# Attention's value products in two column halves, and expert weights turned and widened to channels by tokens

## The diff under test

Value products take two query tiles at a time, with the values (128 keys x 64 channels) as stationary operand: even key tiles go to the left half of the array's columns, odd ones to the right, so the result lies as channels by tokens in two partial sums in the partitions 0 to 63 and 64 to 127 ("sides"). A product with a fixed 0/1 matrix (`same`) joins the sides. They run once a pair is turned, ahead of the transposes of the next tile. ScalarE copies the turned chunks 0 and 2, VectorE 1 and 3.

The gate weights are divided by the softmax sums, turned (`turn_weights`), split, and widened by products with a 0/1 matrix (`pick`) to 64 equal rows per expert; VectorE multiplies these with the joined sides, ScalarE rounds, GpSimd makes the rest. A unit is a pair of tiles and half of the experts. The first two units are widened at the end of the attention block.

```diff
...
-    attn = tile(s, "attn", [P, TILES, EHD])
-    mix = tile(s, "mix", [P, 2, EXPERTS, EHD])
-    mixed = sem("mix_ready")
-
-    def spread(pool, i):
-        pool.tensor_tensor(mix[:, i % 2, :, :],
-                           attn[:, i, :].unsqueeze(1).broadcast_to([P, EXPERTS, EHD]),
-                           rw[:, i, :].unsqueeze(2).broadcast_to([P, EXPERTS, EHD]), ALU.mult).then_inc(mixed, 1)
+    sides = tile(s, "sides", [P, SEQ])
+    rw2 = tile(s, "rw2", [P, TILES, P])
+    pick = tile(s, "pick", [P, EXPERTS * EHD // P, P], F32R)
+    same = tile(s, "same", [P, P])
+    mix = tile(s, "mix", [P, 2, 4, 2 * P])
...
+    pairs = [range(i, min(i + 2, tiles)) for i in range(0, tiles, 2)]
+    units = [(a, h) for a in range(len(pairs)) for h in range(2)]
...
+    def turn_weights(pe, q, at):
+        pe.wait_ge(rn, q + 1)
+        if q:
+            pe.wait_ge(wl, q)
+        for i in groups[q]:
+            last = pe.transpose(bank(at)[:, (i % 4) * P:(i % 4 + 1) * P], rw2[:, i, :], ident[:, :])
+        last.then_inc(wm, 1)
+
+    def join_sides(pe, q, at):
+        pe.wait_ge(ou, groups[q].stop // 2 + groups[q].stop % 2)
+        if q:
+            pe.wait_ge(ac, q)
+        pe.matmul(bank(at)[:, 0:P * len(groups[q])], same[:, :], sides[:, quad_cols(q)], start=True, stop=True).then_inc(aj, 1)
+
+    def widen_weights(pe, u):
+        a, h = units[u]
+        pe.wait_ge(wl, a // 2 + 1)
+        if u >= 2:
+            pe.wait_ge(mw, u - 1)
+        for k in range(4):
+            last = pe.matmul(wide(u)[:, k, :], pick[:, 4 * h + k, :], rwT[:, cols(u)], start=True, stop=True)
+        last.then_inc(ww, 1)
+
+    def weights_high(act, q, at):
+        act.wait_ge(wm, q + 1)
+        act.activation(rwT[:, quad_cols(q)], bank(at)[:, 0:P * len(groups[q])], ACT.Copy).then_inc(wh, 1)
+
+    def weights_low(dve, q, at):
+        low = slice(2 * EXPERTS, 4 * EXPERTS)
+        dve.wait_ge(wh, q + 1)
+        dve.tensor_tensor(rwT[low, quad_cols(q)], bank(at)[low, 0:P * len(groups[q])], rwT[low, quad_cols(q)].bitcast(F32),
+                          ALU.subtract).then_inc(wl, 1)
+
+    def keep_joined(act, q, at):
+        act.wait_ge(aj, q + 1)
+        act.activation(sides[:, quad_cols(q)], bank(at)[:, 0:P * len(groups[q])], ACT.Copy).then_inc(ac, 1)
+
+    def weigh_values(dve, u):
+        at = cols(u)
+        dve.wait_ge(ac, units[u][0] // 2 + 1)
+        dve.wait_ge(ww, u + 1)
+        if u >= 2:
+            dve.wait_ge(ml, u - 1)
+        dve.tensor_tensor(mix[:, u % 2, :, 0:at.stop - at.start], wide(u),
+                          sides[:, at].unsqueeze(1).broadcast_to([P, 4, at.stop - at.start]), ALU.mult).then_inc(mw, 1)
+
+    def round_high(act, u):
+        width = cols(u).stop - cols(u).start
+        act.wait_ge(mw, u + 1)
+        if u >= 3:
+            act.wait_ge(po, through(u - 3))
+        act.activation(mix_hi[u % 3][:, :, 0:width], mix[:, u % 2, :, 0:width], ACT.Copy).then_inc(mh, 1)
+
+    def rest(pool, u):
+        width = cols(u).stop - cols(u).start
+        pool.wait_ge(mh, u + 1)
+        pool.tensor_tensor(mix_lo[u % 3][:, :, 0:width], mix[:, u % 2, :, 0:width], mix_hi[u % 3][:, :, 0:width].bitcast(F32),
+                           ALU.subtract).then_inc(ml, 1)
...
+                pool.memset(pick[:, :, :].bitcast(F32), 0.0).then_inc(pz, 1)
+                pool.memset(sides[:, 0:P], 0.0)
+                pool.memset(rw2[:, :, :], 0.0)
+                pool.tensor_tensor(same[:, :].rearrange("p (h d) -> p h d", h=2), ident[:, 0:EHD].unsqueeze(1).broadcast_to([P, 2, EHD]),
+                                   ident[:, EHD:P].unsqueeze(1).broadcast_to([P, 2, EHD]), ALU.add)
...
+                    if i in (6, 7):
+                        act.wait_ge(pz, 1)
+                        rows = slice(2 * EXPERTS * (i - 6), 2 * EXPERTS * (i - 6) + EXPERTS)
+                        act.activation(pick[rows, :, :].rearrange("r k (j d) -> r (k j) d", j=2),
+                                       ident[rows, rows].unsqueeze(2).broadcast_to([EXPERTS, EXPERTS, EHD]), ACT.Copy)
...
-        probT = tile(g, "probT", [P, 2, CHUNK])
+        probT = [tile(g, "probT", [P, TILES - 2 + 2 * p, 2, P]) for p in range(2)]
...
+        def both_copied(engine, n):
+            engine.wait_ge(tc_act, copies(True, n))
+            if copies(False, n):
+                engine.wait_ge(tc_dve, copies(False, n))
+
+        def place(engine, n):
+            if chunks[n][0] >= 4:
+                engine.wait_ge(pv, chunks[n][0] // 2 - 1)
...
-                def values(n):
-                    i, c, keys = chunks[n]
-                    copied(pe, n)
-                    if c == 0 and i >= 2:
-                        pe.wait_ge(ou, i - 1)
-                    for j in range(keys // P):
-                        a = c * (CHUNK // P) + j
-                        last = pe.matmul(bank(6 + i % 2)[:, 0:P], probT[:, n % 2, j * P:(j + 1) * P],
-                                         v[:, a, :], start=(a == 0), stop=(a == i))
+                def values(p):
+                    pair = pairs[p]
+                    both_copied(pe, first[pair.stop] - 1)
+                    if p >= 2:
+                        pe.wait_ge(ou, p - 1)
+                    rows = probT[(p + len(pairs)) % 2]
+                    for a in range(pair.stop):
+                        side = EHD * (a % 2)
+                        lead = 0 if a <= pair.start else 1
+                        last = pe.matmul(bank(6 + p % 2)[side:side + EHD, lead * P:len(pair) * P], v[:, a, :],
+                                         rows[:, a, lead:len(pair), :], start=(a < 2), stop=(a >= pair.stop - 2),
+                                         tile_position=(0, side), skip_group_check=True)
                     last.then_inc(pv, 1)
 
                 scores(0)
                 for i in range(tiles):
                     if i + 1 < tiles:
                         scores(i + 1)
+                    if i and i % 2 == 0:
+                        values(i // 2 - 1)
                     for n in range(first[i], first[i + 1]):
                         _, c, keys = chunks[n]
                         pe.wait_ge(pr, n + 1)
@@ -1130,9 +1247,14 @@
                             last = pe.transpose(bank(4 + n % 2)[:, j * P:(j + 1) * P], prob[i % 2][:, a:a + P],
                                                 ident[:, :])
                         last.then_inc(tr, 1)
-                        if n:
-                            values(n - 1)
-                values(len(chunks) - 1)
+                    if i == 5:
+                        turn_weights(pe, 0, 2)
+                        join_sides(pe, 0, 3)
+                pe.wait_ge(mr, tiles)
+                widen_weights(pe, 0)
+                pe.wait_ge(ac, 1)
+                widen_weights(pe, 1)
+                values(len(pairs) - 1)
...
-                def result(i):
-                    dve.wait_ge(pr, first[i + 1])
-                    dve.reduce_sum(dsum[:, i:i + 1], den[:, i, 0:first[i + 1] - first[i]], axis=AX.X)
+                def keep_values(p):
+                    pair = pairs[p]
+                    dve.wait_ge(pv, p + 1)
+                    source = bank(6 + p % 2)
+                    if p == 0:
+                        dve.tensor_copy(sides[0:EHD, 0:2 * P], source[0:EHD, 0:2 * P])
+                        dve.tensor_copy(sides[EHD:P, P:2 * P], source[EHD:P, P:2 * P]).then_inc(ou, 1)
+                    else:
+                        dve.tensor_copy(sides[:, pair.start * P:pair.stop * P], source[:, 0:len(pair) * P]).then_inc(ou, 1)
+
+                def normalize(q):
+                    w = slice(groups[q].start, groups[q].stop)
+                    dve.wait_ge(pr, first[groups[q].stop])
+                    dve.reduce_sum(dsum[:, w], den[:, w, 0:q + 1], axis=AX.X)
                     dve.drain()
-                    dve.reciprocal(dsum[:, i:i + 1], dsum[:, i:i + 1])
+                    dve.reciprocal(dsum[:, w], dsum[:, w])
                     dve.drain()
-                    dve.wait_ge(pv, first[i + 1])
-                    dve.tensor_scalar(attn[:, i, :], bank(6 + i % 2)[:, 0:EHD], dsum[:, i:i + 1], None, ALU.mult)\
-                       .then_inc(ou, 1)
+                    for twice in range(2):
+                        last = dve.tensor_tensor(rw2[:, w, 2 * EXPERTS * twice:2 * EXPERTS * twice + EXPERTS], rw[:, w, :],
+                                                 dsum[:, w].unsqueeze(2).broadcast_to([P, len(groups[q]), EXPERTS]), ALU.mult)
+                    last.then_inc(rn, 1)
 
                 maximum(0)
                 for i in range(tiles):
                     if i + 1 < tiles:
                         maximum(i + 1)
-                    if i:
-                        result(i - 1)
-                    for n in range(first[i] + 1, first[i + 1]):
-                        keys = chunks[n][2]
-                        dve.wait_ge(tr, n + 1)
-                        if n >= 2:
```

(269 more changed lines are left out.)

14 lines of the change are left out of this document (7 added, 7 removed).

## The computation

```python
q = jnp.einsum('bte,bted->btd', rw, jnp.einsum('btc,ecd->bted', hidden_states, q_proj))
k = ...
v = ...
scores = jnp.einsum('bqd,bkd->bqk', q, k) * scale
scores = jnp.where(causal, scores, -jnp.inf)
attn = jnp.einsum('bqk,bkd->bqd', jax.nn.softmax(scores, axis=-1), v)
mixed = attn[:, :, None, :] * rw[..., None]
return jnp.einsum('bted,edc->btc', mixed, o_proj)
```

## The kernel as it stood

| what | value |
|---|---|
| time, median of 3 runs | 778.68 us (775.95 to 779.09) |
| the profiled execution | 775.53 us, span 773.7 us |
| spans of cores 0, 2, 4, 6 (10 tiles) | 734.3, 732.9, 736.4, 734.1 us |
| spans of cores 1, 3, 5, 7 (16 tiles) | 772.0, 772.1, 770.0, 773.7 us |
| busy in the span, core 7 | TensorE 86%, VectorE 73%, ScalarE 54%, GpSimd 45% |
| attention, core 7 | about 270 to 346 us |
| turning and projection, core 7 | about 347 to 411 us |

### Its profile

How to read it: one execution, slowest core, us unless ns; L and a number is a source line. 1 busy time by engine, 2 the same in 40 slices (tenths; PEclk the granted TensorE clock), 3 DMA queues, 4 the chain that set the end, 5 groups by cost and what they waited for, 6 DMA issues and landing times. The chain is left out here.

```text
span 773.7 us, 11175 instructions; the slowest of 8 cores (732.9 to 773.7 us)
## 1 busy us (share of the span) xinstructions
PE 663.3 (86%) x3936; PEld 494.8 (64%) x3936; DVE 563.3 (73%) x1118; ACT 419.8 (54%) x724; POOL 346.7 (45%) x232
## 2 busy tenths in 40 slices
PE   4969888999999789999998758938968789889885
PEld 1656676788888578989995443413422578777754
DVE  1885677767776646755564877997998489999934
ACT  2854342232222145432333568887899599999920
POOL 3420462012010010005630648766779679999920
PEclk9989987999999969999999867978979889999998
DMA  5524403000000000000002000000000111211221
GB/s 127 165 74 146 163 1 88 0 1 1 0 1 1 1 1 1 1 1 3 1 1 79 17 1 1 0 0 2 1 1 3 33 55 54 60 53 52 52 69 41
DMA packets 20902, 26.18 MB, mean 34 GB/s; under 512 B 5364, under 2 KB 16214, under 8 KB 20582
## 3 DMA queue, kind: packets, MB, share of 16 engines
q1 hardware_dynamic: 20838, 25.38, 10.8%
HBM read 23.71 MB, written 1.66 MB: 33 GB/s over the span
## 5 line engine op out<-in xcount | busy, mean ns | idle before, releaser
L2677 DVE TENSOR_TENSOR_SCAN h<-da,state,PS 128x384 f32<-128x384 f32 x128 | 116.0, 987 | 6.3 <-PE PS L2532 5.6
L997 DVE SCALAR_TENSOR_TENSOR acc<-PS,rw,acc 128x192 f32<-128x192 f32 x192 | 70.8, 413 | 34.5 <-PE PS L914 16.6
L2660 POOL TENSOR_TENSOR hc<-h,c_sb 128x768 f32<-128x768 f32 x43 | 78.1, 1838 | 9.6 <-DVE h L2677 9.5
L825 POOL TENSOR_TENSOR mix<-attn,rw 128x1024 f32<-128x1024 f32 x16 | 30.4, 1905 | 108.2 <-PE PS L1242 79.0
L2532 PE MATMUL PS<-ident,tok 128*128 128x128 f32 x384 | 66.2, 290 | 14.2 <-DVE h L2677 10.2
L914 PE MATMUL PS<-wmoh_hi,xhi 128*128 128x512 f32 x192 | 63.1, 410 | 3.1 <-POOL xlo L874 3.1
L2068 POOL TENSOR_TENSOR dt<-dt,u 128x1024 f32<-128x1024 f32 x22 | 53.6, 2436 | 25.1 <-ACT dt L2284 22.3
L2532 PEld LDWEIGHTS PS<-ident,tok 128*128 128x128 f32 x384 | 44.7, 146 | 28.6 <-DVE h L2677 25.2
L2607 ACT ACTIVATE tok<-dtu,b_cols 128x512 f32<-128x512 f32 x96 | 61.8, 709 | 0.0
L914 PE MATMUL PS<-wmoh_lo,xhi 128*128 128x512 f32 x192 | 61.6, 402 | 0.0
L914 PE MATMUL PS<-wmoh_hi,xlo 128*128 128x512 f32 x192 | 61.5, 402 | 0.0
(11 more groups left out here) (297 smaller groups left out, 1755.2 us busy)
## 6 DMA issues: line engine op xcount, KB each, us to landing
c_sb<-bc_rows SPq DMA_DIRECT2D x32, 192.0 KB, 3.0
toep<-kernel_rows SPq DMA_DIRECT2D x1, 4096.0 KB, 18.0
scratch<-in_Wmoh SPq DMA_DIRECT2D x2, 1536.0 KB, 9.9
xT<-in_xT SPq DMA_DIRECT2D x4, 512.0 KB, 8.1
tok<-in_x SPq DMA_DIRECT2D x1, 2048.0 KB, 13.9
wo_in<-in_Wo SPq DMA_DIRECT2D x1, 1024.0 KB, 5.6
w_x_in<-in_W_in SPq DMA_DIRECT2D x2, 512.0 KB, 5.8
dt<-in_W_dt SPq DMA_DIRECT2D x1, 1024.0 KB, 5.5
```

Of the source, the lines that this page charges most:

```text
L825: pool.tensor_tensor(mix[:, i % 2, :, :], attn[:, i, :].unsqueeze(1).broadcast_to([P, EXPERTS, EHD]), rw[:, i, :].unsqueeze(2).broadcast_t ...
L997: op = dve.scalar_tensor_tensor(acc[:, i % 2, e % 4, :], expert(e), rw[:, i, e:e + 1], acc[:, i % 2, e % 4, :], ALU.mult, ALU.add)
L2660: pool.tensor_tensor(hc_at[p % 3][:, :, 0:width], h[:, s_ % 2, 2 * j:2 * j + 2, 0:width], c_sb[:, s_ % 3, 0:width].unsqueeze(1).broadcast_ ...
L2677: dve.tensor_tensor_scan(h[:, s_ % 2, m, 0:width], da[:, s_ % 2, m, 0:width], fill_bank(("b", s_, m))[:, 0:width], first, ALU.mult, ALU.ad ...
```

## On the chip

| | before | after |
|---|---|---|
| time, median | 778.88 us (775.95 to 780.2, 4 runs) | 804.09 us (803.31 to 806.53, 4 runs) |
| spans of cores 1, 3, 5, 7 (16 tiles) | 772.0, 772.1, 770.0, 773.7 | 801.6, 801.3, 799.8, 800.7 |
| spans of cores 0, 2, 4, 6 (10 tiles) | 734.3, 732.9, 736.4, 734.1 | 745.0, 745.5, 745.3, 747.8 |

The account below looks back on a forecast made before the run. The prediction took TensorE as the bound on the slowest, 16-tile cores where the change acts. It summed 8 us saved in projection against 1 us lost in attention and 1 us on memsets: 6 us less, 772.5 us, range 762 to 785.

Parts of the forecast that it names:

- The halves overlap: Attention: 136 value products at 0.22 us, 30 us of TensorE, become 15 us if the two column halves overlap.
- Attention loses 1 us: Attention: loop no longer TensorE's; four-chunk tile 5.7 us, plus 2 to 3 in every second, nearly today's 6.9; loss 1 us.
- The projection stage saves 8 us: Projection stage: 14 us of transposes go, 7 us of widening products and some 3 us of weight turnings come; 8 us saved.
- 1 us for larger memsets: Start of gating: the larger memsets were given a loss of 1 us.
- The forecast's strongest way to a slower kernel: Attention: column halves don't overlap, 15 us stay and stand bare in ScalarE's wait, time 787 us; slower in all 0.25.

## Looking back

### Why the prediction was wrong

The change was forecast at 772.5 us (762 to 785), 6 us faster, and took 804.09 us, 25 us slower (ratio 1.0334, interval 1.0297 to 1.0371). The main cause is the order of work in attention: a pair's value products stand in one lump ahead of the next tile's transposes, and ScalarE must wait for these transposes, and copy two chunks of them, before its next exponentials. It took 16.1 us on the odd cores, which compute 16 tiles and set the time (attention, from its first scores to the first projection product, went from 79.8 to 95.9 us). With the products put in pieces behind each turned chunk attention took 83.3 us, with the copy of the third 512 keys (chunk 2) given to VectorE 84.2 us, and with both 76.6 us, 3.2 less than before the change; part of these gains is TensorE's clock, told of below.

- **The halves overlap: right.** The prediction had the 30 us of value products fall to 15 if the two column halves run at once. A record of 256 columns took 0.113 us on average (28 in 3.17 us), as much as a transpose of 128 columns (0.11 us). The records of the two halves start 7 ns apart and a pair of them every 0.216 us, which is what one 256-column record of plain floats takes on the whole array in the wave branch's output products. The Trainium skill (TensorEngine Tiling (Array Packing), "When to Use Tiling") gives column tiling a factor of 2 where the left operand's free dimension is 64, as with the 64 value channels here, and the trace agrees (0.113 against 0.216 us a record). The 15 us saved on TensorE lay under other waits.
- **Attention loses 1 us: this step failed.** The mechanism was seen (ScalarE's second copy ahead of the exponentials, every second tile with its lump ahead of the transposes) and its total was mis-sized: 16.1 us. For the tiles it was worked out for it was nearly right: a four-chunk tile without a lump was put at 5.7 us and took 5.7; one with a lump was to take 2 to 3 us more and took 8.5 on core 7, so a pair took 14.2 us where it had taken 13.6. But this was then taken for all tiles, and the shorter ones were not summed: before, tiles with two or three chunks had taken 3.2 to 5.5 us, with the value products of single chunks in the gaps of the copies. The six distances between tiles that hold a lump went from 27.6 to 38.8 us, and from the last scores to the first projection product it took 4.5 us more (21.3 in place of 16.8). In total ScalarE waited for transposes 42.0 us in the stretch from the first to the last scores, where it had been 28.0. Lines of the waits on core 7, of the kernel after and before: who waited for whom, us in total, times, longest.

```profile
ACT probT L1330 <- PE PS L1247: 42.0, 20, 4.5
```

```profile
ACT probT L1189 <- PE PS L1130: 28.0, 14, 3.2
```

- **The clock: left out of the sum.** With TensorE waiting more, its granted clock on core 7 stayed near the lower level (1.2 GHz) from 273 to 300 us (mean 0.53), where it had been back at the full level by 286 us. With the products in pieces it was at 1.00 from 286 us again, so the 12.6 us won by that hold both parts. An estimate of the clock's part comes from cores of the same code. In four neighbouring distances between tiles core 7 took 6.1, 4.3, 5.9 and 4.6 us at granted clocks of 0.50, 0.57, 1.00 and 0.62; core 5 took 5.7, 3.3, 5.7 and 3.7 us at 0.66 and then 1.00. A later distance took 6.7 us at 0.74 on core 7 and 5.5 us at 1.00 on core 3. Together about 3.7 of the 11.9 us by which the distances grew on core 7 are clock, and the larger part is the waiting itself.
- **The projection stage saves 8 us: this step failed, with the other sign.** It lost 7.6 us (61.7 to 69.3). The other engines were held against TensorE's 3.1 us a unit one by one (1.2 and 2.4 us), as if each needed only to be faster. But a unit (two tiles, half of the experts) passes VectorE (1.22 us), ScalarE (1.06), and GpSimd (2.42) in a row, each in its own fixed order with layer norm work in between, and there is no slack left to catch up. TensorE waited for GpSimd's subtraction 7.6 us in three places, the longest 3.6 us; on core 7 after:

```profile
PE PS L1396 <- POOL wmoh_lo L912: 7.6, 3, 3.6
```

  With three quarters of the subtraction left out the stage took 64.3 us; with it issued as four operations (2.85 us a unit) 73.4 us. The whole stage on core 7, before and after, gives the other terms (stretch, length, busy us (instructions) of PE, PEld, DVE, ACT, POOL; clock, DMA share, GB/s):

```profile
349.30:411.00 61.70, 61.17 (x519) 60.76 (x520) 35.72 (x87) 18.39 (x35) 28.24 (x17) 1.00 0.02 6
```

```profile
370.20:439.40 69.20, 61.28 (x479) 58.99 (x478) 41.21 (x67) 21.40 (x27) 39.25 (x18) 0.95 0.01 5
```

  TensorE stood idle for 7.9 us in place of 0.5, and was busy as long as before though its work had shrunk, since it was granted half its clock in two stretches:

```profile
370.30:373.70 3.40, 3.40 (x18) 3.40 (x17) 1.23 (x1) 1.33 (x2) 3.05 (x2) 0.50 0.00 0
418.10:421.50 3.40, 3.40 (x19) 3.40 (x18) 3.40 (x4) 1.06 (x1) 3.24 (x2) 0.50 0.02 5
```

  The first came behind a wait of 2.1 us at the start of the stage, the second behind the wait of 3.6 us for GpSimd. A projection record took 0.21 us there and 0.12 otherwise, so the two cost about 3.4 us (an estimate: half of their 6.8 us). That leaves about 57.9 us of work at the full clock, 3.3 less than before. The forecast's counts gave 4 us (14 less for transposes, 7 and 3 more); its other 4 us had no row behind them, and did not come. So the 7.5 us that the stage lost on core 7 are 7.4 more of idle time and 3.4 of clock, less 3.3 of work.
- **1 us for larger memsets: right in kind, too small.** They stand ahead of TensorE's first gating product and cost 2.7 us; moved back, the distance to that product was the old one (11.7 us, before 11.8, with the change 14.5).
- **The forecast's strongest way to a slower kernel: halves that don't overlap, 787 us.** They overlapped, and the time came out 17 us above that. The half of it that said the products would stand bare in ScalarE's wait was the one that counted; it did not need the other half.

Of the gating's late start (6.7 us) 2.7 us are the memsets. Some 3 us more come from unchanged code in the wave branch, told of below. Together with 16.1 and 7.6 us this makes 30 us up to the projection's end; in the profiled executions the spans of the 16-tile cores grew by 27 to 30 us, the median time by 25 (the profiled execution of the kernel before, 775.53 us, lay 3 us under its median).

### What to carry to other kernels

When a faster operation takes TensorE off the bound, sum the new loop for each kind of round, from one engine's restart to its next, and compare every kind with its old duration; a lump of work belongs behind the step that another engine waits for, in pieces that fill the gaps of the copies. A pipeline whose stages are each faster than the consumer can still starve it if every item passes all of them in a row and other work cuts in between: count the item's path, and the room the buffers give it. Where TensorE is let wait, count its clock too: here it took 3.4 us of a stage of 69. And what one engine clears at the start of a block stands in line ahead of the first input it makes.

### What the runs showed of the hardware that was not expected

A long GpSimd operation stopped a VectorE operation of one input. In the wave branch, which the change does not touch, VectorE scales eight slices; on core 3 the longest took 0.48 us before and 3.69 us after (min, median, max in ns):

```profile
L795 DVE TENSOR_SCALAR qg<-qg,lastg x8: 205/482/484, 85.9 to 88.1; 128x512 f32<-128x512 f32 x6, 128x1 f32<-128x1 f32 x2
```

```profile
L795 DVE TENSOR_SCALAR qg<-qg,lastg x8: 203/478/3694, 85.4 to 90.9; 128x512 f32<-128x512 f32 x6, 128x1 f32<-128x1 f32 x2
```

The timeline of core 3 after shows why:

```profile
85.42 5.93 DVE L795 TENSOR_SCALAR qg<-qg,lastg 128x1 f32<-128x1 f32 x8
...
86.56 3.71 POOL L336 TENSOR_TENSOR wmoh_lo<-scratch,wmoh_hi 128x1536 fp32r<-128x1536 f32 x1 [6.54 <-ACT wmoh_hi L329]
```

GpSimd's subtraction began among the eight scalings, and the scaling that began at 86.86 lasted until 90.56, just past the subtraction's end at 90.27. Before the change the subtraction began at 88.15, when the last scaling had begun at 88.10. All four 16-tile cores had the stall in the profile after and none before, and the output products of the branch spread over 22.5 to 24.0 us in place of 20.3. The subtraction came earlier because the load that it waits for landed earlier beside the scalings; why it did so in the changed kernel was not found. It does not come with the change each time: of the 24 such cores in the profiles of the six variants of the changed kernel, four had no stall, and their products spread over 20.3 to 20.4 us. The layer norm scalings in the projection stage show the same, 4.3 to 4.5 us for four where 1.38 us was usual. The Trainium skill (SBUF — State Buffer, "SBUF: two separate sides") says that VectorE and GpSimd share a pair of ports, that a VectorE operation needs it in a two-port performance mode or with two SBUF inputs (the latter only against a GpSimd operation that reads SBUF), and that whichever engine starts first holds it for its whole instruction while the other is blocked. The rows agree on the blocking (3.69 us beside a subtraction of 3.71 us). That the scalings, which have one tensor input, run in such a mode is not shown by any row.
